# Gate exponential between gelu tiles, keys before queries for two experts, and three narrower waits in a four-stage transformer tower

### Which function is being tuned?

```python
h = tok(x)                                   # patches, 12-head softmax attention, 768-wide gelu FF
h = layernorm(h + attn(h))                   # stage 1: mixture of 4 attention experts
h = layernorm(h + ffn(h))                    # stage 2: 8 experts of 192 -> 768 -> 192, top 2 of a gate
h = layernorm(h + decay_attn(h))             # stage 3: attention with silu and decay
h = layernorm(h + class_and_patch_ffn(h))    # stage 4

# stage 1, for every expert e
q, k, v = heads(x @ wq[e].T), heads(x @ wk[e].T), heads(x @ wv[e].T)
outs.append((softmax(where(mask, q @ k.T * scale, -1e30)) @ v) @ wo[e].T)
fused = concatenate(outs, -1)
return silu(fused @ w_gate.T) * (fused @ w_up.T)

# stage 2
probs = softmax(x @ gate_w + gate_b)         # its exponential is the gate exponential
comb = top 2 of probs, divided by their sum
h = gelu_tanh(x @ w1[e] + b1[e]);  y = h @ w2[e] + b2[e]
return sum(comb[e] * y[e]) + spectral part
```

### What was edited?

1. The FF's second product waited for all six gelu tiles; now its first five matmuls of the first token tile wait for five, and the sixth for all.
2. In stage 1 the first values of expert 0 are multiplied before its first scores instead of behind them.
3. For experts 2 and 3 the keys are projected and copied out before the queries, as they were for expert 1; the waits count accordingly, and the keys wait for the first copy-out of values of the expert before alone.
4. The first gate-and-up product in turn 12 waits for 7 copy-outs of values instead of 8.
5. In stage 2 ScalarE does the gate exponential after four of expert 0's gelu tiles instead of after six, with a table load for it ahead of the wait.

```diff
@@ ScalarE
-                act.wait_ge(s["qk1_mm"], 3 * e + (1 - x if e == 1 and x < 2 else x) + 1)
+                act.wait_ge(s["qk1_mm"], 3 * e + (1 - x if e >= 1 and x < 2 else x) + 1)
...
-                    qk_out(2, t - 2)
+                    qk_out(2, 3 - t)
                 elif e == 1 and t == 3:
-                    qk_out(3, 0)
+                    qk_out(3, 1)
...
                 elif e == 1 and t == 3:
-                    qk_out(3, 1)
+                    qk_out(3, 0)
...
-                hidden(hT[:, e % 2], R_MOE + NF * e, ACT.Gelu_apprx_tanh)
                 if e == 0:
+                    hidden(hT[:, 0], R_MOE, ACT.Gelu_apprx_tanh, range(4))
+                    act.activation(spare[:, 1:2], neghalf[:, 0:1], ACT.Exp)
                     act.wait_ge(s["lg_sub"], 1)
                     act.activation(lg, lg, ACT.Exp).then_inc(s["lg_exp"], 1)
+                    hidden(hT[:, 0], R_MOE, ACT.Gelu_apprx_tanh, range(4, NF))
+                else:
+                    hidden(hT[:, e % 2], R_MOE + NF * e, ACT.Gelu_apprx_tanh)
@@ TensorE
-            pe.wait_ge(s["h_act"], jobs[0])
+            pe.wait_ge(s["h_act"], jobs[0] - 1)
             for i in range(NT):
                 for f in range(NF):
+                    if i == 0 and f == NF - 1:
+                        pe.wait_ge(s["h_act"], jobs[0])
...
-                if x == 1 and e == 1:
-                    pe.wait_ge(s["v1_done"], 1)
+                if x == 1 and e >= 1:
+                    pe.wait_ge(s["v1_done"], 2 * e - 1)
...
                 if x == 2:
-                    pe.wait_ge(s["qk1_done"], 3 * e + (2 if e == 1 else 1))
+                    pe.wait_ge(s["qk1_done"], 3 * e + (2 if e >= 1 else 1))
...
+            values_in(0, 0)
             scores1(0)
-            values_in(0, 0)
             scores1(1)
...
                 elif e == 0:
-                    project1(2, t - 2)
+                    project1(2, 3 - t)
...
                 elif e == 1:
+                    project1(3, 1)
                     project1(3, 0)
-                    project1(3, 1)
...
-                    pe.wait_ge(s["v1_done"], 2 * EA)
+                    pe.wait_ge(s["v1_done"], 2 * EA - 1)
                     gate_up(2, first[:3])
```

More of the change, by code:

```diff
@@ L118, in vit_tower @@
         neghalf = sb("neghalf", [P, NT])
-        spare = sb("spare", [P, 1])
+        spare = sb("spare", [P, 2])
         causal = sb("causal", [P, S])
@@ L749, in _ @@
             hidden(ffh, R_FF1, ACT.Gelu)
-            act.activation(spare[:, :], neghalf[:, 0:1], ACT.Exp)
+            act.activation(spare[:, 0:1], neghalf[:, 0:1], ACT.Exp)
             turned_weights(2)
@@ L881, in _ @@
             part_out(nth(4, 1), 1, xs, (4, 5))
-            act.activation(spare[:, :], neghalf[:, 0:1], ACT.Gelu_apprx_tanh)
+            act.activation(spare[:, 0:1], neghalf[:, 0:1], ACT.Gelu_apprx_tanh)
             for e in range(EM):
@@ L895, in _ @@
                     weights_high(w3x, wqk3)
-            act.activation(spare[:, :], neghalf[:, 0:1], ACT.Silu)
+            act.activation(spare[:, 0:1], neghalf[:, 0:1], ACT.Silu)
             act.wait_ge(s["zeros_made"], 2)
@@ L926, in _ @@
             act.activation(gate3[0:DB, 1, :], gate3[0:DB, 1, :], ACT.Sigmoid).then_inc(s["gate3_done"], 1)
-            act.activation(spare[:, :], neghalf[:, 0:1], ACT.Gelu)
+            act.activation(spare[:, 0:1], neghalf[:, 0:1], ACT.Gelu)
             part_out(nth(6, 0), 0, xs, (4, 5), both_here=True)
```

### Where does the old version spend its time?

How to read it: one execution, slowest core, us unless ns; L and a number is a source line. 1 busy time by engine, 2 the same in 40 slices (tenths; PEclk the granted TensorE clock), 3 DMA queues, 4 the chain that set the end, 5 groups by cost and what they waited for, 6 DMA issues and landing times.

```text
span 398.2 us, 8780 instructions
## 1 busy us (share of the span) xinstructions
PE 377.0 (95%) x3602; PEld 310.4 (78%) x3602; DVE 242.2 (61%) x712; ACT 172.5 (43%) x302; POOL 69.3 (17%) x113
## 2 busy tenths in 40 slices
PE   8999899999899899989999899999999999999993
PEld 7988779779567575676577698899899898788783
DVE  1567756813299897996364577557658208676443
ACT  1255543471455666644524806325324411541420
POOL 7140010430013231432010400000000200304003
PEclk9999999999999999999999999999999999989999
DMA  8999900000249600000008984404411000000001
GB/s 198 263 203 211 193 17 2 1 2 0 50 124 299 160 2 2 3 2 2 2 0 211 267 210 128 137 10 132 140 21 39 2 0 2 2 2 2 0 2 40
DMA packets 28725, 30.69 MB, mean 77 GB/s; under 512 B 4867, under 2 KB 24137, under 8 KB 28686
## 3 DMA queue, kind: packets, MB, share of 16 engines
q1 hardware_dynamic: 28220, 29.96, 30.4%
q10 hardware_dynamic: 306, 0.17, 0.2%
q0 software_dynamic: 160, 0.01, 0.0%
HBM read 29.73 MB, written 0.39 MB: 76 GB/s over the span
## 4 chain that ended last, share of the span: by engine, by line
PE 62%; DVE 16%; issue 6%; SPq 5%; DMA 5%; ACT 3%; POOL 2%; DVEq 0%; POOLq 0%
PE ps L1533 57%; PE ps L1537 4%; SPq L360 4%; DMA wide<-in_w 3%; DVE front L1204 2%; DMA front<-in_x 2%; DVE front L1193 2%; DVE front L1182 1%; POOL rstd L529 1%; DVE bn L1034 1%; PE ps L1545 1%; DVE front L1194 1%; DVE xn L1049 1%; DVE front L1184 1%; DVE front L1205 1%
## 5 line engine op out<-in xcount | busy, mean ns | idle before, releaser
L1533 PE MATMUL ps<-halves 128*128 128x512 f32 (+2 forms) x380 | 84.4, 376 | 1.7 <-ACT front L747 1.7
L1533 PEld LDWEIGHTS ps<-halves 128*128 128x128 f32 x380 | 66.4, 188 | 14.2 <-ACT front L747 2.6
L1533 PE MATMUL ps<-wide,front 128*128 128x192 f32 x432 | 72.0, 327 | 0.0
L1533 PEld LDWEIGHTS ps<-wide,front 128*128 128x128 f32 x432 | 70.4, 190 | 1.0 <-issue 0.5
L1533 PEld LDWEIGHTS ps<-front 64*32 64x32 f32 (+3 forms) x1488 | 51.4, 132 | 20.5 <-issue 9.4
L1533 PE MATMUL ps<-front 64*32 64x64 f32 (+3 forms) x1488 | 60.0, 241 | 5.8 <-issue 2.3
L747 ACT ACTIVATE front<-ps,colc 128x512 f32<-128x512 f32 x60 | 39.6, 690 | 52.5 <-PE ps L1533 52.4
L573 POOL TENSOR_TENSOR front<-front 128x768 f32<-128x768 f32 x16 | 23.6, 1473 | 71.9 <-DVE front L1205 71.9
L1336 DVE SCALAR_TENSOR_TENSOR xn<-ps,small,xn 128x192 f32<-128x192 f32 x28 | 9.7, 409 | 28.8 <-PE ps L1533 28.8
L1194 DVE TENSOR_TENSOR front<-front 128x768 f32<-128x768 f32 x16 | 24.0, 1502 | 0.5
L1533 PE MATMUL ps<-xT,turned 128*64 128x256 f32 (+1 forms) x96 | 22.6, 458 | 1.4 <-ACT front L785 1.4
(11 more groups left out here) (280 smaller groups left out, 549.8 us busy)
## 6 DMA issues: line engine op xcount, KB each, us to landing
wide<-in_w SPq DMA_DIRECT2D x8, 576.0 KB, 5.4
wide<-in_w SPq DMA_DIRECT2D x8, 384.0 KB, 5.7
wide<-in_w SPq DMA_DIRECT2D x16, 192.0 KB, 6.4
front<-in_a2w SPq DMA_DIRECT2D x5, 576.0 KB
front<-in_a1w SPq DMA_DIRECT2D x5, 384.0 KB
front<-in_x SPq DMA_DIRECT2D x3, 512.0 KB, 7.7
front<-in_w_qkv SPq DMA_DIRECT2D x2, 576.0 KB, 7.4
front<-in_a1w SPq DMA_DIRECT2D x5, 192.0 KB
```

The source lines that it names most:

```text
L1533: return pe.matmul(o, l, r, start=start, stop=stop)
```

### How fast was the old version?

| | |
|---|---|
| time, median of 3 runs (lowest to highest) | 400.26 us (399.39 to 400.82) |
| time of the profiled execution | 399.92 us |
| its span in the profile | 398.2 us |
| granted TensorE clock, mean | 0.995 |
| busy: PE / DVE / ACT / POOL | 95% / 61% / 43% / 17% |
| chain that ended last: PE / DVE / issue / DMA / ACT | 62% / 16% / 6% / 5% / 3% |
| last of the FF's gelu tiles, ACT L747 | starts 85.94 us, takes 0.69 us |
| the gate's shifted logits ready, DVE L1274 | starts 218.32 us, takes 0.19 us |
| table loads around the gate exponential, ACT L889 and L747 | 1.28 us each, at 220.98 and 223.99 us |
| starts of the softmax's first step, DVE L1182, in the chain | 137.14, 141.29, 145.78, 157.29, 161.44, 165.93, 170.64, 180.71 us |
| first copy-out of values of expert 1, ACT L785 | starts 123.74 us, takes 0.48 us |
| second copy-out of values of expert 1, ACT L785 | starts 127.28 us, takes 0.47 us |

### What was predicted before the run?

The prediction took TensorE's standing still for ScalarE, with nothing else to do, as the limit where the change acts. Gains of 0.75 + 2.1 - 0.25 = 2.6 us, less a little, gave 397.8 us, range 396.4 to 399.5 us.

### Faster or slower?

The kernel now needs 0.7% less time.

| | before | after |
|---|---|---|
| median of the runs taken side by side (22 each) | 400.22 us | 396.93 us |
| lowest to highest | 396.69 to 402.93 us | 394.33 to 400.3 us |
| profiled execution | 399.92 us | 394.33 us |
| its span | 398.2 us | 392.6 us |

The ratio of after to before is 0.993, with a 95% interval of 0.9909 to 0.995; it leaves out the few slow executions, those over 1.5% above the fastest of their kernel. Of 400.2 us that is 2.8 us less, between 2.0 and 3.6 us. The two medians lie 3.3 us apart, inside that interval. The profiled execution of after happens to be its fastest run, so the 5.6 us between the two spans must not be read as the effect of the change.

What follows compares the result with a forecast made beforehand.

Steps and rivals of the forecast that it cites:

- Feed-forward wait: FF's second product: five matmuls needing only the earlier gelu tiles fill TensorE's 0.78 us wait for the last, gaining about 0.75 us.
- Three waits on the second copy-out of values: Stage 1: TensorE's gaps of 0.62, 0.74 and 0.84 us go and come through nearly whole, gaining 2.1 us.
- The forecast's rival: Stage 1: earlier projections push ScalarE's copies before exponentials VectorE awaits; three places lose about 1 us each, 402 us; slower 0.04.
- First values in front of the first scores: Stage 1: values use a 1.14 us gap but last about 1.5 us; scores start about 0.35 us later, 0.25 us lost.
- Gate exponential: Stage 2: TensorE's 1.26 us wait at 226 us goes, but it waits at expert 2's gelu instead; counted 0.
- the fixed landing: Stage 2: expert 3's weights, queued behind transfers starting near 210 us, land no earlier; ScalarE waits until 239.70 us.
- The sum: Whole kernel: 0.75 + 2.1 - 0.25 = 2.6 us gained, less a little that doesn't come through: 397.8 us.

### Why was the prediction right, and where its sizes were off?

**The main cause.** The kernel is faster because four places where TensorE stood still for ScalarE, with work at hand whose inputs were ready, no longer stop it. With keys in front of queries for two experts and one wait for copied values narrowed, and nothing else changed, the attention stage took 102.31 us instead of 104.73. With the feed-forward part's wait narrowed alone, its stretch took 21.50 us instead of 22.53. Both single kernels were faster in time too, by 2.1 us (0.7 to 3.4) and 1.8 us (0.5 to 3.0). The whole change measured 2.8 us (2.0 to 3.6), where 2.5 us were forecast (397.8 us, from 400.26).

**Feed-forward wait: right, undersized.** The forecast was 0.75 us, the gap that PE's row shows. It gave 1.03 us in all five kernels that had it, to within 0.01 us. The row shows less than is lost: the weight loads stood 1.20 us there and the matmuls 0.78 us. The Trainium skill, in Perfetto Trace Analysis, section Summary: the profiler window per engine type, gives the end of a matmul in the profile as an estimated one. The trace fits that, without proving it to be the reason: 1.03 us came back where 0.78 us were shown.

**Three waits on the second copy-out of values: right, two of three gaps undersized.** The argument was that the softmax steps behind them hung on TensorE, so the gaps of 0.62, 0.74 and 0.84 us would come through nearly whole, 2.1 us. The kernel with this piece alone gained 2.42 us there: 0.56, 1.01 and 1.07 us at the three places, 2.64 us in all, plus 0.14 us of a stall that was shorter in this profile, less about 0.35 us in new waits that the forecast didn't have (for the copy-out of the queries, and for the softmax on GpSimd). The two errors ran against each other. The first place is the least certain: in the four other kernels with this piece it gave 0.30 to 0.88 us, the second 1.01 to 1.02 and the third 1.07 to 1.08. The forecast's rival, that earlier projections would push ScalarE's copies in front of the exponentials and cost 1 us at each place, didn't happen.

**First values in front of the first scores: right in kind, oversized.** The forecast was a loss of 0.25 us. The scores did start later (7.06 us after the first projection instead of 6.78), and TensorE's 1.14 us wait came back as one of 1.19 us before the second scores. But those started 9.18 us after the first projection instead of 9.14. The loss is 0.04 us. The step that missed is the distance from the first scores to the second: 2.36 us before, because the values were multiplied in between, and 2.12 us when only VectorE's reading stood there. The piece swaps one wait for another, and is worth nothing.

**Gate exponential: the mechanism right, the fixed landing wrong.** The forecast was nothing, because ScalarE goes on to wait for expert 3's weights, whose transfer is queued behind the class weights (the weights of stage 4). In the profile of the changed kernel that is so: the gap of 1.26 us was gone and the wait behind it grew from 0.46 to 1.29 us. The step that missed is that the transfer "lands no earlier", taken as a fixed time for which TensorE waits in any case. Six profiles with the transfers in that order have it 27.7 to 29.9 us after the first class transfer, and with the two earliest of them TensorE had no such wait at all:

| kernel | weights of expert 3 ready | to expert 1's down-product |
|---|---|---|
| before | 29.88 us | 34.50 us |
| keys in front of queries and the narrower wait of turn 12, alone | 29.21 us | 33.83 us |
| whole change except the moved gate exponential | 27.91 us | 33.70 us |
| feed-forward wait alone | 27.72 us | 33.70 us |
| whole change | 29.12 us | 33.72 us |
| gate exponential moved, alone | 28.31 us | 32.92 us |
| whole change, weights of expert 3 fetched ahead of the class weights | not waited for | 32.14 us |
| the same except the moved gate exponential | not waited for | 33.72 us |

Both times count from the first transfer of class weights. The table reads as one rule: the stretch is the landing plus 4.6 us, or TensorE's own time if that is longer, and the own time is 33.70 us with the exponential behind six gelu tiles and 32.14 us, seen in one profile, with it behind four. So, by an estimate from these rows, moving the gate exponential (the gate piece) is worth nothing when the weights take 29.1 us or more, and 1.56 us when they take 27.5 or less. Over the six landings of the table, an estimate worked out from them, it is worth 0.56 us on average. With the weights fetched first, where nothing behind it waits, it was worth 1.58 us in the profile and 2.0 us between the medians.

**The sum: near, and in part by luck.** The parts, as the profiles gave them, are 1.03 + 2.42 - 0.04 us, and 0.56 us on average for the gate: 4.0 us, against 2.5 forecast and 2.8 (2.0 to 3.6) measured. What they miss is in stage 1, the attention stage. It took 102.62, 104.33, 103.18 and 102.35 us in the four profiles of kernels with both its pieces (keys in front of queries, values in front of scores), and 104.73, 104.44 and 104.71 us in the three with neither: 1.51 us less on average, not 2.38. With that in place the parts give 1.03 + 1.51 + 0.56 = 3.1 us, inside what the runs measured.

Where the 0.9 us between 2.38 and 1.51 went is in sight. TensorE stalls for no semaphore's sake in turn 4 of the attention stage (expert 1, first tile), for 0.83 to 1.11 us in the four kernels with scores first and for 0.99 to 1.83 us in the four with values first, 1.01 and 1.41 us on average. After the longest of these stalls the granted clock fell, which cost 1.6 us in one of the four profiles. In the changed kernel a stall of 0.32 us stands where the gap of 0.62 us was. The forecast had no such stalls, and it undersized the gaps; the one error covered the other. Whether the change makes these stalls longer is open; eight profiles don't settle it.

### What carries over to other kernels?

Where an engine waits for the last of several copies, look for work that needs only the earlier ones: reordering two projections by PSUM bank for two experts, with one wait narrowed, gave 2.4 us in one profile for no extra instruction. Price such a gap by the start-to-start distance of the work around it and not by the idle time printed on the matmul's row. Before counting a removed gap, go to the next wait behind it and ask what sets its end; if that is a transfer, take its landing from several profiles: one trace shows one value of a time that varied by 2.2 us here.

### What did the runs show of the hardware?

**TensorE stalls without a semaphore, at fixed places of the stream and for varying times.** In the middle of the products of scores in turn 4, between the fourth and the fifth of twelve records, it stood for 0.83 to 1.83 us in all eight profiles. At about 48 us, after 33 of 64 products, it stood for 0.54 to 1.23 us in six profiles and not at all in two. Smaller ones, of 0.32 and 0.17 us, stand before the keys' projection of turn 2 in two profiles. The Trainium skill, in Runtime: NRT & Kernel Launch, section Instruction fetch mechanics, says that instructions stream in by blocks over a queue of their own and that crossing a block's edge is mostly hidden. The page of the kernel before shows 28 packets on a queue for instructions; by the skill's page the stalls could be its refills, here not hidden, but no run shows it.

**Such a stall can cost more than itself.** In the kernel with the whole change except the moved gate exponential, the stall of turn 4 was the longest, 1.83 us. Busy time of PE, PEld, DVE, ACT and POOL with their instructions, then the granted clock, DMA share and GB/s, in that kernel:

```profile
100.00:133.00 33.00, 31.43 (x380) 20.93 (x381) 26.73 (x45) 20.61 (x38) 7.12 (x5) 1.00 0.64 167
133.00:140.00 7.00, 5.55 (x78) 3.76 (x77) 5.56 (x8) 2.41 (x5) 1.72 (x2) 0.76 0.50 111
```

The granted clock, at 1.00 of 2.4 GHz before the stall, was 0.76 on average behind it, which is 1.2 GHz for part of that window, and the timeline of PE has the next groups at nearly half speed:

```profile
134.45 0.71 PE L1533 MATMUL ps<-front 64*128 64x128 f32 x8 [1.83 <-issue]
135.10 1.54 PE L1537 MATMUL ps<-ident,front 128*128 128x128 f32 x6
136.56 2.89 PE L1533 MATMUL ps<-xT,turned 128*64 128x256 f32 x16
```

The transposes took 1.54 us where they take 0.88, the projection 2.89 where it takes 1.95. Turn 5 began 5.82 us after turn 4, where the changed kernel has 4.22 us: 1.6 us lost in this one execution, which is the main reason why its stage 1 took 104.33 us in spite of the change. In the other seven profiles the granted clock of the same window was 1.00, though one of them had a stall of 1.69 us.

**The scatter from run to run goes with the granted clock.** Of the 22 runs of the changed kernel, the nine with a mean granted clock of 0.990 or more took 395.5 us on average, and the eleven with 0.986 or less 398.4 us. The changed kernel had 0.988 on average, and the kernel before, in its runs beside the experiments, 0.989. Whether the change itself lowers the clock a little isn't settled by that.

**A switch of ScalarE's function cost its table load and no more.** Timeline of all engines of the kernel before, from 204 to 242 us:

```profile
220.27 0.69 ACT L747 ACTIVATE front<-ps,colc 128x512 f32<-128x512 f32 x1 [0.44 <-PE ps L1533]
220.98 1.28 ACT L889 ACT_TABLE_LOAD   x1
222.27 0.23 ACT L889 ACTIVATE small<-small 128x32 f32<-128x32 f32 x1
```

The Trainium skill, in ScalarE: Activation LUTs, section What ACT_TABLE_LOAD costs, gives about 1283 ns for the load and 2.66 us for a switch with its drain. The trace agrees with the first, 1.28 us, and not with the second: in the kernel before the last gelu ended at 220.96 us, the load began at 220.98 us, and the exponential at 222.27 us, so the switch took 1.31 us.
